# Attention scores of a head pair as two products in two row halves, one product for the sums, and reordered norms and weight splits

## The diff under test

The two heads of a pair get 64 rows each of one key tile (parts of a head at rows 0, 16 and 48 of its half, the maximum's rows at 32 to 47). A score is then a product over 64 rows, placed in the row half of its head, and the two of a pair are issued one after the other; before, they were products over 128 rows, up to three to a unit, alternating with transposed scores. One key copy per pair replaces two, with the constant ones that select the maximum's rows added as the copy's bias; the copy of the maxima is done twice, once per half. SUM and R, two items of four products each with two copies between, become one item N: one float32 product with a constant matrix spreads each head's sum over its 32 rows, VectorE inverts all 512 columns and multiplies. The layer norms of batches 1 to 3 of self attention are done in one go before the first maxima, not in three parts. ScalarE makes the high part of the output weights later, GpSimd orders its weight splits and masks differently, and in the experts the first weight splits, the router's low parts and the blank table are reordered.

```diff
-    SCORES_IN = (3, 3, 3, 3, 2, 2, 0, 0)
+    SCORES_IN = (4, 2, 4, 2, 2, 2, 0, 0)
...
-            put(2, "SUM", -1 if g == 0 else 0, (g - 1) % HG, late=True)
-            put(4, "R", -1 if g == 0 else 0, (g - 1) % HG)
+            put(2 if g == 0 else 5, "N", -1 if g == 0 else 0, (g - 1) % HG, late=True)
...
-                    elif kind == "SUM":
+                    elif kind == "N":
                         pe.wait_ge(o_out, b * HG + i + 1)
-                        for t in range(TT):
-                            ins = pe.matmul(out[:, 4 * t:4 * t + 4], OT[:, i % 2, t * P:(t + 1) * P],
-                                            const["pick_sums"], start=True, stop=True)
-                    elif kind == "R":
-                        for back in (1, 2):
-                            wait_read(pe, (n[0], n[1] - back))
-                        for t in range(TT):
-                            ins = pe.matmul(out[:, t * P:(t + 1) * P], inv_rows[:, t].rearrange("p j d -> p (j d)"),
-                                            ident, start=True, stop=True)
+                        ins = pe.matmul(out, const["spread"], OT[:, i % 2, :], start=True, stop=True)
...
-                    pe.matmul(psum[:, S_BANK + s % 2, :], QT[:, h // 2, t * P:(t + 1) * P], KT[:, h, :],
-                              start=True, stop=True).then_inc(scores_ready, 1)
+                    half = P // 2 * (h % 2)
+                    rows = slice(half, half + P // 2)
+                    pe.matmul(psum[:, S_BANK + s % 2, :], QT[rows, h // 2, t * P:(t + 1) * P], KT[rows, h // 2, :],
+                              start=True, stop=True, tile_position=(half, 0)).then_inc(scores_ready, 1)
...
-                    c = 2 * (UNITS * g + u) + i
-                    if c >= 3:
-                        pe.wait_ge(probs_ready, b * TILES + c - 2)
...
+                    c = 2 * (UNITS * g + u)
+                    if c >= 2:
+                        pe.wait_ge(probs_ready, b * TILES + c - 1)
...
+                    outs = [psum[:, C_BANK + (c + i) % 3, :] for i in range(2)]
                     if cross:
-                        ins = pe.matmul(out_c, ident_b, mask_biasT[:, t, :], start=False, stop=True)
-                    ins.then_inc(scoresT_ready, 1)
+                        for out in outs:
+                            pe.matmul(out, ident_b, mask_biasT[:, t, :], start=True, stop=False)
+                    for i, out in enumerate(outs):
+                        rows = slice(P // 2 * i, P // 2 * (i + 1))
+                        pe.matmul(out, KT[rows, pair, t * P:(t + 1) * P], QT[rows, pair, :], start=not cross, stop=True,
+                                  tile_position=(P // 2 * i, 0)).then_inc(scoresT_ready, 1)
...
-                            if due:
+                            for _ in range(min(due, 2)):
                                 scores(b + ahead, group, s)
                                 due, s = due - 1, s + 1
 
                         next_scores()
-                        scores_transposed(b, g, u, 0)
+                        scores_transposed(b, g, u)
                         for item in early:
                             item_products(item, b, n)
                             n = next_item(n)
-                        next_scores()
-                        scores_transposed(b, g, u, 1)
...
-                        for j in range(2):
-                            ins = act.activation(KT[0:96, 2 * i + j, :], src[0:96], ACT.Copy,
-                                                 scale=const["keep_head"][0:96, j:j + 1])
+                        ins = act.activation(KT[:, i, :], src, ACT.Identity, bias=const["key_marks"][:, i % GP:i % GP + 1])
...
-                        ins = act.copy(QT[96:P, GP * i:GP * i + GP, :],
-                                       src[96:P].unsqueeze(1).to_broadcast([32, GP, S]))
+                        for half in (0, P // 2):
+                            at = slice(half + HALF_MAX, half + HALF_MAX + HD)
+                            ins = act.copy(QT[at, GP * i:GP * i + GP, :], src[at].unsqueeze(1).to_broadcast([HD, GP, S]))
...
-                        dve.reciprocal(inv_sums[:].rearrange("p t j -> p (t j)"), src[:, 0:4 * TT]).then_inc(inverted, 1)
+                        dve.reciprocal(inv_rows[:], src).then_inc(inverted, 1)
                         dve.wait_ge(inverted, b * HG + i + 1)
-                        ins = dve.tensor_copy(inv_rows[:], inv_sums[:].unsqueeze(3).to_broadcast([P, TT, 4, PAD]))
-                    elif kind == "R":
-                        o = OT[:, i % 2, :]
-                        ins = dve.tensor_tensor(o, o, src, ALU.mult)
+                        ins = dve.tensor_tensor(o, o, inv_rows[:], ALU.mult)
...
-                        norms_of(dve, settled_stats, range(TT, 2 * TT), scratch)
+                        norms_of(dve, Count(dve, stats_step, stats_steps[0]), range(TT, NT), scratch)
...
-                        if not cross and first and u in (2, 4):
-                            norms_of(dve, settled_stats, range((u // 2 + 1) * TT, (u // 2 + 2) * TT), scratch)
```

More of the change, by code:

```diff
@@ L26 @@
 PAD = 32
+PLACES, HALF_MAX = (0, 16, 48), 32
 EPS = 1e-5
@@ L146, in attention @@
     count = lambda units: sum(len(early + late) for early, late in units)
-    END = [("SUM", 0, HG - 1), ("R", 0, HG - 1), ("OUT", 0, 0), ("OUT", 0, 1)]
+    END = [("N", 0, HG - 1), ("OUT", 0, 0), ("OUT", 0, 1)]
     IN_FIRST = len(prologue) + count(items(0, first=True))
@@ L179, in attention @@
         OT = sb("OT", [P, 2, S])
-        inv_sums, inv_rows = sb("inv_sums", [P, TT, 4]), sb("inv_rows", [P, TT, 4, PAD])
+        inv_rows = sb("inv_rows", [P, S])
         OT_h, OT_l = sb("OT_h", [P, HG, S], F32R), sb("OT_l", [P, HG, S], F32R)
@@ L188, in attention @@
         else:
-            x_in, x_rest_in, cleared, marked = sem("x_in"), sem("x_rest_in"), sem("cleared"), sem("marked")
+            x_in, x_rest_in, cleared = sem("x_in"), sem("x_rest_in"), sem("cleared")
         new_stats = sem("new_stats")
+        stats_steps = []
         item_ready, item_read = sem("item_ready"), [sem("item_read_0"), sem("item_read_1")]
@@ L282, in load, with normalise_first @@
                 one(X[:, TT:NT, :], x_rows[:, TT:NT, :], x_rest_in)
-        def normalise_first(dve, settled):
+        def normalise_first(dve):
+            settled = Count(dve, stats_step)
             if cross:
@@ L293, in normalise_first @@
             settled.settle()
+            stats_steps.append(settled.n)
             if cross:
@@ L299, in normalise_first, with high_weights @@
                 dve.wait_ge(cleared, 1)
[L301 to L314, removed]
+        def high_weights(act, i):
+            if i in (0, 3):
+                act.wait_ge(wo_in if i else weights_in, 16)
+            act.copy(weights[i][0][:], wide[i]).then_inc(w_high, 1)
         def low_weights(pool, i):
@@ L432, in prepare @@
                     low_weights(pool, 0)
-                    low_weights(pool, 1)
+                    if not cross:
+                        low_weights(pool, 1)
                     for i, item in enumerate(prologue):
@@ L438, in prepare @@
                         if cross and item == ("T", 0, KC - 1):
+                            low_weights(pool, 1)
+                        if cross and item == ("K", 0, 0):
                             pool.wait_ge(mask_in, 16)
@@ L457, in step @@
                 def step(b, g, n, first, last):
+                    values = (n[0], n[1] - 3)
                     for u, (early, late) in enumerate(items(g, first, last)):
@@ L467, in step @@
                         if u == 5 and g == 3 and not last:
+                            wait_read(pool, values)
                             for v in range(3):
@@ L474, in step @@
                         for item in early + late:
-                            if item[0] == "R":
+                            if item[0] == "N":
                                 split_weighted(b + item[1], item[2], n)
@@ L483, in _ @@
                 n = sections(pool, prepare, step)
-                split_weighted(B - 1, HG - 1, next_item(n))
+                split_weighted(B - 1, HG - 1, n)
                 pool.wait_ge(norm_step, 2 * HG * B + 2)
@@ L570, in scores, with scores_transposed @@
                         pe.wait_ge(max_ready, b * (SCORES * HG) + SCORES * g + s - 1)
-                    pe.matmul(psum[:, S_BANK + s % 2, :], QT[:, h // 2, t * P:(t + 1) * P], KT[:, h, :],
-                              start=True, stop=True).then_inc(scores_ready, 1)
-                def scores_transposed(b, g, u, i):
+                    half = P // 2 * (h % 2)
+                    rows = slice(half, half + P // 2)
+                    pe.matmul(psum[:, S_BANK + s % 2, :], QT[rows, h // 2, t * P:(t + 1) * P], KT[rows, h // 2, :],
+                              start=True, stop=True, tile_position=(half, 0)).then_inc(scores_ready, 1)
+                def scores_transposed(b, g, u):
```

(116 more changed lines are left out.)

## The computation

```python
x = x + attn(layernorm(x))            # self attention, own layernorm with gain and bias, residual inside
x = x + xattn(layernorm(x), ctx, ctx, mask)   # cross attention, biases, mask
x = x + ffn(layernorm(x))             # top 2 of 8 experts: 4 MLP (gelu), 4 KAN (rswaf basis), routed by gate_W

# both attentions, per batch and head, head size 16
scores = q @ k.T / 4                  # 512 x 512
att    = softmax(scores)              # cross: masked first
out    = (att @ v) @ w_out + b_out
```

## Where the time went without the edit

| | before |
|---|---|
| median of 3 runs, us | 2316.0 (2313.36 to 2317.31) |
| profiled execution, us | 2322.61 |
| its span, us | 2320.8 |
| mean granted TensorE clock, share of full speed | 0.952 |
| TensorE busy, us (share of the span) | 2082.9 (90%) |
| VectorE busy, us | 1439.6 (62%) |
| ScalarE busy, us | 1129.7 (49%) |
| GpSimd busy, us | 666.3 (29%) |

### Its profile

The page is one execution under the profiler, slowest core; times in us unless marked ns, Lnnn a source line. Parts: engine busy times, 40 slices in busy tenths (PEclk is TensorE's granted clock), DMA queues, the critical chain, the costliest instruction groups (busy, mean ns, idle before and its releaser), DMA issues. The chain is left out here.

```text
span 2320.8 us, 38328 instructions
## 1 busy us (share of the span) xinstructions
PE 2082.9 (90%) x12243; PEld 1637.1 (71%) x12280; DVE 1439.6 (62%) x2997; ACT 1129.7 (49%) x1606; POOL 666.3 (29%) x654
## 2 busy tenths in 40 slices
PE   4488989769999997588999988899999999999997
PEld 3255655445555554477988877798889888998887
DVE  7755666436555654357666655567676767676674
ACT  5366666446565653232222233455465645564554
POOL 4154654443131310434687700001000010001001
PEclk9799999869999998798999999999999999999998
DMA  2333434410000000941547559999899989999863
GB/s 100 96 109 123 152 111 158 141 45 10 19 28 0 0 1 19 277 136 50 177 150 223 172 213 390 375 364 364 349 379 376 377 342 366 377 378 361 349 258 119
DMA packets 160128, 466.06 MB, mean 201 GB/s; under 512 B 23779, under 2 KB 94178, under 8 KB 130736
## 3 DMA queue, kind: packets, MB, share of 16 engines
q1 hardware_dynamic: 153040, 457.95, 52.8%
q0 software_dynamic: 7008, 7.18, 1.7%
HBM read 379.65 MB, written 87.56 MB: 201 GB/s over the span
## 5 line engine op out<-in xcount | busy, mean ns | idle before, releaser
L1834 PE MATMUL psum<-k_w,k_basis_h 128*128 128x256 f32 (+1 forms) x3040 | 638.5, 308 | 16.8 <-DVE k_basis_l L1911 16.7
L1834 PEld LDWEIGHTS psum<-k_w,k_basis_h 128*128 128x128 f32 x3040 | 495.0, 192 | 49.8 <-DVE k_basis_l L1911 19.1
L1834 PE MATMUL psum<-k_w,k_basis_l 128*128 128x256 f32 (+1 forms) x1520 | 464.6, 306 | 0.0
L1803 ACT ACTIVATE k_square<-k_a,marks 128x1024 f32<-128x1024 f32 x152 | 173.7, 1143 | 387.6 <-DVE k_a L1930 298.0
L1781 POOL DMA_INDIRECT out<-k_Y,k_token x38 | 69.5, 1830 | 907.5 <-DVE k_Y L1978 820.3
L1834 PEld LDWEIGHTS psum<-k_w,k_basis_l 128*128 128x128 f32 x1520 | 292.0, 192 | 12.2
L1911 DVE SCALAR_TENSOR_TENSOR k_basis_l<-k_square,k_basis_h 128x1024 fp32r<-128x1024 f32 x228 | 279.5, 1226 | 7.8
L801 DVE CUSTOM_DVE_ANT_0 psum<-psum,x_mask_bias 128x512 f32<-128x512 f32 x256 | 176.0, 704 | 144.0 <-PE psum L571 133.8
L1806 ACT ACTIVATE k_square<-k_square 128x1024 f32<-128x1024 f32 x228 | 241.9, 1061 | 7.2
L804 DVE TENSOR_REDUCE s_neg_max<-psum 128x1 f32<-128x512 f32 x256 | 168.0, 686 | 103.8 <-PE psum L571 103.5
L1540 ACT ACTIVATE m_hidden<-psum,m_b 128x512 f32<-128x512 f32 x128 | 88.0, 688 | 292.8 <-PE psum L1482 276.4
(11 more groups left out here) (306 smaller groups left out, 4029.3 us busy)
## 6 DMA issues: line engine op xcount, KB each, us to landing
k_w<-w_split SPq DMA_DIRECT2D x152, 1024.0 KB, 8.2
first_w<-w_split SPq DMA_DIRECT2D x38, 2048.0 KB, 7.9
k_w<-w_split SPq DMA_DIRECT2D x38, 2048.0 KB, 10.4
c_raw<-in_kan_sl_W SPq DMA_DIRECT2D x128, 256.0 KB, 3.7
w_split<-c_high SPq DMA_DIRECT2D x128, 256.0 KB, 2.5
w_split<-c_low SPq DMA_DIRECT2D x128, 256.0 KB, 2.9
listed<-d_blank SPq DMA_DIRECT2D x1, 8712.0 KB, 35.1
first_taken<-listed SPq DMA_DIRECT2D x19, 264.0 KB, 2.8
```

Source lines behind the costliest of these rows:

```text
L1803: ins = act.activation(s, a1[:], ACT.Tanh, bias=const["grid"][:, u:u + 1])
L1834: ins = pe.matmul(o, x[:, r, q, at], w[:, part, q, :], start=(first and q == 0 and i == 0 and opens), stop=(last and q == 3 and i == 2), s ...
```

## Expected

TensorE's order of work was taken to bound both attentions. 3.5 us a group over 32 groups, 112 us, plus perhaps 8 us from norms and splits, made 2316 less 120, 2196 us, with a range of 2130 to 2262 us.

## Measured

The edit cost 9.8% of the run time.

The changed kernel takes 2541.2 us (median of 4 runs, 2538.9 to 2550.1), the kernel before beside it 2316.1 us: a ratio of 1.098, 95% interval 1.095 to 1.101. It is 225 us slower. The profiled execution has a span of 2538.6 us.

What follows compares the result with a forecast made beforehand.

Steps and rivals of the forecast that it cites:

- TensorE's order of work bounds both attentions: Self and cross attention: TensorE, busy 90 and 94% against some 55 to 65% for VectorE and ScalarE, sets the pace.
- The clock of 0.98: Self and cross attention: the granted clock, read from the profile before; the forecast had no term for its change.
- The two halves stream at the same time, so up to 3.7 us a group goes: Score products in the attentions: 32 a group take 7.4 us; overlapping row halves save at best half, 3.7 us.
- VectorE swaps a small inverse and a copy for a wide inverse: nearly even: Softmax sums in the attentions: VectorE's work, like ScalarE's key copy saved against a second maxima copy, nearly balances.
- The saved TensorE time: Sums and their inverse, 0.95 and 1.05 us, become one product of about 0.9 us: 1.1 us a group goes.
- Two scores in a row wait for two maxima, so not all of the gain comes: Attentions: TensorE stands still for VectorE more often, so 3.5 us a group is taken of up to 4.8.
- The norms done at once and the earlier splits add 8 us: Layer norms done at once and the experts' earlier weight splits: a further gain of perhaps 8 us.
- The way to the other side that was named: Attentions: halves run one after the other, pairs stall; a group grows 0.5 us, about 2332 us; chance of slower 0.05.
- pairs that stall: Attentions, part of the strongest way to the other side: each pair of scores stalls on the maxima.

## Looking back

### Why the prediction was wrong

The forecast was 2196 us, faster by 120 us; the kernel took 2541 us, slower by 225 us. The main cause is in two parts that add up, the scores over row halves and VectorE's wide inverse of the softmax sums. With the scores put back to all 128 rows and nothing else the time fell by 115 us, with the inverse replaced by a constant by 80 us, and with both by 187.5 us, to 2353.7 us. In the traces the two attentions grew by 216 us: TensorE's idle time in them rose from 76 to 168 us, its stretches at half clock cost 169 us in place of 17 (half of its busy time in them), and its work at full clock fell by only 28 us, to 647 us.

- **"TensorE's order of work bounds both attentions."** Right as far as it went: TensorE was busy 90 and 94% of the two stretches. What the step left out is what the change does to TensorE's idle time, which grew by 93 us, and to its clock. The clock of 0.98 was taken as given and did not hold: time at half clock in the attentions rose from about 61 to 379 us. One group of eight products for the weighted values takes 1.06 us at full clock and 1.94 us at half.
- **"The two halves stream at the same time, so up to 3.7 us a group goes."** A group is four heads of one batch. The mechanism was right: the second product of a pair starts 0.004 us after the first. The step that failed is the size of the term. It counted what streams and not what going over from whole-array products to half products costs: 0.327 us to the first half product instead of 0.230, and 0.422 us out of a pair instead of 0.233. A lone pair thus takes 0.327 + 0.004 + 0.422 = 0.753 us up to the next whole-array start, two products over all rows 0.230 + 0.230 + 0.233 = 0.693 us. Only where two pairs stand in a row does a little come back. Against the same order with products over all rows, the halves saved 26 us of TensorE's work at full clock, 0.8 us for each of the 32 groups and not up to 3.7: all of it in self attention, where more pairs stand in a row, and nothing in cross attention. The Trainium skill says in "TensorEngine Tiling (Array Packing)", under "Key Properties", that a change of tiling mode drains the engine; the 0.10 and 0.19 us here agree with it, though a trace shows the distance between starts and not the drain.
- **What the halves then cost.** With the same order and the same waits, products over all rows cut half-clock time from about 379 to 139 us, and half of the difference, 120 us, is about the 115 us that came back. With the row halves in the old order, one score at a time, cross attention went from 522 to 614 us and its clock from 0.85 to 0.72; there the stream went over between whole array and halves 747 times in place of 427, and fewer products ran side by side. That they run side by side helps: with both scores of a pair in the same half the kernel took 2708.5 us. That run had as many changes of form as the changed kernel and still a lower clock, 0.847 for 0.893, so the number of changes is not the whole reason. Why the clock falls, for the changes or for products over half the rows as such, stays open, since every product over 64 rows brought changes with it.
- **"VectorE swaps a small inverse and a copy for a wide inverse: nearly even."** This is the other step that failed. The small inverse took 0.26 us and the copy a mean of 0.63 us; the wide one takes 3.36 us, 32 times, 107 us on VectorE. It holds back the next maxima and one of the two PSUM banks through which these steps and the projections pass in turn, and TensorE falls idle behind it: 168 us in the two attentions, 128 us with the constant in its place. With this part alone in the kernel before, that kernel grew from 2313.8 to 2404.2 us. The saved TensorE time was no match. It was forecast as 1.1 us a group from the busy times of the two old steps, the sums and their inverse, 0.95 and 1.05 us; from start to start they took 0.81 us each, and the new product 0.96 us in the median, so that 0.66 us went, 21 us in all. In the kernel before with this part alone the new product took 0.56 us, and 1.06 us went, nearly the forecast.
- **"Two scores in a row wait for two maxima, so not all of the gain comes."** Right in direction, and far too small. With both main causes taken out, cross attention still was 43 us longer than before at a clock of 0.98, and TensorE's waits there for exponentials and maxima had grown from 12 to 42 us, half of them for ScalarE's exponentials, which the step did not name. That the order in pairs makes these waits is read from the trace, not isolated by a run.
- **"The norms done at once and the earlier splits add 8 us."** The experts gained 11 us; the first exponential came 19 us later. What the norms gained in the first group by being done beforehand was not measured apart.
- **The way to the other side that was named**, halves one after another and 2332 us, was not the one: the halves ran together, and the price lay in the inverse, in the changes of form, and in the clock, for which the forecast had no term. Its other half, pairs that stall, is seen in the trace: with both main causes taken out the kernel was still 39 us slower than before, and its waits in cross attention had grown, which no run isolated.

### What to carry to other kernels

Before products are split over halves of the array, count how often the stream goes over to the halves and back: here each such round cost 0.29 us, more than the 0.23 us that a pair's overlap saved. It paid a little in self attention, where more pairs stand in a row; what longer rows of half products would give was not measured. Cost every operation that changes its width from a row of that operation; one that took 0.26 us on 16 columns took 3.36 us on 512. Where a forecast counts on a granted clock near 1, give the clock a term of its own in the range: by the half-clock sum above the row halves cost their 115 us here almost wholly through it.

### What was not expected of the hardware

- VectorE's reciprocal took 3.357 us for 128x512 float32, where a multiply and add with constants, of the same shape, took 0.691 us. The Trainium skill calls it an iterative divide with a repeat count of 8 in "VectorE: DVE Perf Modes", section "First, the fixed hardware budget"; the ratio of the rows here is 4.9, and no run here shows the count.
- The busy share does not tell the granted clock: self attention with both scores of a pair in the same half was busy 87% at a clock of 0.68, the kernel before 85% at 0.93. A part of this is circular, since the same work fills more of the time at half clock: in the stretches at full clock alone the two were busy 79 and 90%. But with the inverse left out and with all rows in place of halves these were 83% over both attentions alike, at 251 and 139 us of half clock.
- The two losses added up nearly exactly, 80 and 115 us alone and 187.5 us together, although each acts largely through the clock. Half of TensorE's busy time at half clock, the time that the clock costs by this count, is 169 us in the changed kernel, 55 us with products over all rows and 117 us without the inverse: 114 us of the one loss and 52 us of the other.
